# Norm chain of an attention kernel moved ahead by most of a batch, weights kept on chip and rounded in place, batch 0 prepared by halves

## The edit

The sums of batch b+2 are made in step `SUM_STEP[b]` of batch b, its inverse norms in the middle of batch b, and the layer norm and squares of batch b+3 in batch b too. Spread 0 is gone: batch 0 is done by halves (`left`, `right`: one tile of 128 rows each), with a 128 x 128 matrix of ones by blocks that sums the squares and gives each row its head's sum at once, into `acc` and `den`. All weight pieces have a place of their own in `weights` (64 KB of a partition), are loaded once and are rounded in place; the scale is made in batch 5 and all rounding comes in batches 5 to 7 (before: in batches 2 to 7, the scale in batch 2). A stacking transfer now writes 64 partitions of one operand instead of 32 partitions of both. `x` is loaded batch by batch. `warm`, `head_sum`, `xq` and the squares of batch 0 lie in buffers that are used for other things later.

```diff
-        w1q = sb("w1q", [P, KC * F], bf16)
-        w2q = sb("w2q", [P, FC * T], bf16)
+        weights = sb("weights", [P, 2 * WPIECES, WP], f32)
...
+        first = stacks[1][:, :, :, :, :].rearrange("p s h t n -> p (s h t n)").bitcast(f32)
+        first = first.rearrange("p (v s g n) -> p v s g n", v=2, s=2, g=NT)
+        sq0 = [[first[:, 0, s, g, :] for g in range(NT)] for s in range(2)]
+        v0 = [[first[:, 1, s, g, :] for g in range(NT)] for s in range(2)]
...
-        SUM_STEP = 3
-
-
-        turns = [("sums", 0, 0), ("sums", 1, 0), ("scores", 0, 0), ("scores", 0, 1)]
+
+        SUM_STEP = (3, 1, 0, 0, 0, 0)
+
+
+        turns = [("sums", 1, 0), ("scores", 0, 0), ("scores", 0, 1)]
         for b in range(B):
             for s in range(STEPS):
                 nb, ns = (b, s + 1) if s + 1 < STEPS else (b + 1, 0)
                 if nb < B:
...
-        TERNARY_V = {3: (11, 12), 4: (14, 15), 5: (1, 2), 6: (4, 5), 7: (7, 8)}
-        TERNARY_P = {2: (10,), 3: (13,), 4: (0,), 5: (3,), 6: (6,), 7: (9,)}
-        LOADS = {3: (0,), 4: (1, 2, 3), 5: (4, 5, 6), 6: (7, 8, 9)}
-        order_v = [j for b in sorted(TERNARY_V) for j in TERNARY_V[b]]
-        order_p = [j for b in sorted(TERNARY_P) for j in TERNARY_P[b]]
-
...
+        LOADS = {-1: (0, 1), 0: (2, 3, 4), 1: (5, 6, 7), 2: (8, 9, 10, 11), 3: (12, 13, 14, 15)}
+        SUMS = {0: (0, 1), 1: (2, 3, 4), 2: (5, 6, 7), 3: (8, 9, 10, 11), 4: (12, 13, 14, 15)}
+        SCALED = 5
+        TERNARY_V = {5: (0, 1, 2), 6: (5, 6, 7), 7: (11,)}
+        TERNARY_P = {5: (3, 4), 6: (8, 9, 10), 7: (12, 13, 14, 15)}
+        ROUNDED_V, ROUNDED_P = 7, 9
+
+        def rounded(j):
...
+        def nth(b, g=NT - 1):
+
+            return g + 1 if b == 0 else b + 2
+
+        def halves(b):
+            return [(0, slice(0, 1)), (1, slice(1, 2))] if b == 0 else [(NT - 1, slice(0, NT))]
+
+        def stack(eng, b, s, h, gs, signal):
+
+            for a in range(2):
+                if s == 0:
+                    src = parts[HD * h:HD * h + HD, 0:2, gs, :]
+                    src = src.rearrange("p c g n -> p c (g n)")
+                else:
+                    src = parts[HD * h:HD * h + HD, 2 + a, gs, :].rearrange("p g n -> p (g n)")
+                    src = src.unsqueeze(1).broadcast_to([HD, 2, (gs.stop - gs.start) * T])
+                dst = stacks[b % 2][64 * a:64 * a + 64, s, h, gs, :].rearrange("p g n -> p (g n)")
+                eng.dma_start(dst, src).then_inc(signal[h // 2], 16)
 
...
+            load_x(0, slice(0, 1))
...
+            load_x(B, slice(1, 2))
...
-            spread(0)
-            for j in range(2):
-                load_piece(j, False)
-            sp.wait_ge(unit_ready[1], 1)
+            for s in (1, 0):
+                parts_ready(0, s, 0)
+                for h in range(2):
+                    stack(sp, 0, s, h, slice(0, 1), stacked_first)
+            for j in LOADS[-1]:
+                load_piece(j)
+            for s in (1, 0):
+                parts_ready(0, s, 1)
+                for h in range(GH):
+                    stack(sp, 0, s, h, slice(1, 2), stacked)
             load_context(2)
-            stack(sp, 0, 0)
...
             for b in range(B):
+                if b > 0 and b + 1 < B:
+                    sp.wait_ge(probs_used, STEPS * b)
+                if b + 1 < B:
+                    load_values(b + 1)
                 if b + 3 < B:
-                    sp.wait_ge(unit_ready[1], b + 2)
+                    sp.wait_ge(unit_ready[1], nth(b + 1))
                     load_context(b + 3)
-                for j in LOADS.get(b, ()):
-                    load_piece(j, True)
+                    load_x(b + 3, slice(NT * (b + 3), NT * (b + 4)))
                 if b + 1 < B:
                     if b > 0:
                         sp.wait_ge(scores_ready, UNITS * b)
-                    stack(sp, b + 1, 0)
-                    stack(sp, b + 1, 1)
-                    if b > 0:
-                        sp.wait_ge(probs_used, STEPS * b)
-                    load_values(b + 1)
-                if b < 2:
-                    for j in range(WBUF + 8 * b, WBUF + 8 * b + 2):
-                        load_piece(j, False)
+                    for s in (1, 0):
+                        parts_ready(b + 1, s, NT - 1)
+                        for h in range(GH):
+                            stack(sp, b + 1, s, h, slice(0, NT), stacked)
                 if b + 2 < B:
                     spread(b + 2)
-                if b == 0:
-                    for j in range(WBUF + 2, WBUF + 8):
...
             own = Own(pool, pool_own, 0)
-            squares_k(0)
+            low(0, 1, halves(0)[0])
             squares_k(1)
             squares_q(1)
-            low(0, 1)
+            low(0, 1, halves(0)[1])
+            squares_k(2)
+            squares_q(2)
             for b in range(B):
-                if b + 2 < B:
-                    squares_k(b + 2)
-                    squares_q(b + 2)
-                if b == 2:
+                if b == SCALED:
                     pool.wait_ge(wsum_ready, 1)
                     nc.gpsimd.partition_all_reduce(wtot[:, :], wsum[:, :], P,
                                                    bass.bass_isa.ReduceOp.add).then_inc(wtot_ready, 1)
                 if b + 1 < B:
-                    low(b + 1, 1)
-                    low(b + 1, 0)
+                    low(b + 1, 1, halves(b + 1)[0])
+                    low(b + 1, 0, halves(b + 1)[0])
+                if b + 3 < B:
+                    squares_k(b + 3)
+                    squares_q(b + 3)
                 for j in TERNARY_P.get(b, ()):
...
+            def squares0(s, g):
+                if s == 1:
+                    act.wait_ge(ctx0_in[g], 16)
+                else:
+                    act.wait_ge(xn_ready, nth(0, g))
+                nc.scalar.activation(sq0[s][g], (xn, kin)[s][0][:, g, :], ACT.Square).then_inc(squares0_ready[s], 1)
+
+            def norm0(s, g):
+                act.wait_ge(v0_ready[s], g + 1)
+                own.add(nc.scalar.activation(rfull[s][:, g, :], v0[s][g], ACT.Ln, scale=LN_SCALE))
+                own.wait()
+                nc.scalar.activation(rfull[s][:, g, :], rfull[s][:, g, :], ACT.Exp, scale=-0.5).then_inc(y0_ready[s], 1)
 
...
             nc.scalar.preload_act_table_set("natural_log_exp_and_others")
-            rstd(0)
-            act.wait_ge(xn_ready, 1)
-            nc.scalar.activation(sq[0][:, :, :], xn[0][:, :, :], ACT.Square).then_inc(squares_ready[0], 1)
-            take_sums(0)
-            rstd(1)
-            norm_log(0)
-            norm_estimate()
-            high(0, 1)
-            high(0, 0)
+            left, right = halves(0)
+            squares0(1, 0)
+            rstd(0, left)
+            squares0(1, 1)
+            squares0(0, 0)
+            norm0(1, 0)
+            rstd(0, right)
+            norm0(0, 0)
+            high(0, 1, left)
+            squares0(0, 1)
+            high(0, 0, left)
+            for s in (1, 0):
+                act.wait_ge(low_ready[s], 1)
+                for h in (2, 3):
+                    stack(act, 0, s, h, slice(0, 1), stacked_first)
+            norm0(1, 1)
+            rstd(1, halves(1)[0])
+            norm0(0, 1)
+            high(0, 1, right)
+            high(0, 0, right)
             take_sums(1)
+            exps(0, 0)
             norm_log(1)
             norm_estimate()
-            rstd(2)
-            stack(act, 0, 1)
-            exps(0, 0)
+            rstd(2, halves(2)[0])
             exps(0, 1)
 
             for b in range(B):
+                taken = SUM_STEP[b] + 2 if b + 2 < B else STEPS
                 for step in range(2, STEPS):
-                    if step == 2 and b + 1 < B:
-                        high(b + 1, 1)
-                    if step == 3 and b + 1 < B:
-                        high(b + 1, 0)
+                    if step == taken:
+                        take_sums(b + 2)
+                    if b + 1 < B and step == (2 if b > 0 else 5):
+                        high(b + 1, 1, halves(b + 1)[0])
+                    if b + 1 < B and step == (3 if b > 0 else 6):
+                        high(b + 1, 0, halves(b + 1)[0])
+                    if step == taken + 1:
+                        norm_log(b + 2)
+                    if step == taken + 2:
+                        norm_estimate()
                     if step == 4 and b == B - 1:
                         rows_estimate(slice(0, TILES - 2))
-                    if step == 5 and b + 2 < B:
-                        take_sums(b + 2)
                     if step == 5:
                         tail_log(b, 0)
                     if step == 6:
                         tail_estimate(0)
-                        if b + 2 < B:
-                            norm_log(b + 2)
-                    if step == 7:
-                        if b + 2 < B:
-                            norm_estimate()
                         if b + 3 < B:
-                            rstd(b + 3)
```

(160 more changed lines are left out.)

182 lines of the change are left out of this document (85 added, 97 removed).

## What the kernel has to compute

```python
x = x + xattn(layernorm(x, axis=-1), ctx, ctx)      # q, k, v: (8, 256, 512), 8 heads of 32 rows
x = x + ffn(layernorm(x, axis=-1), w1, w2)

def xattn(q, k, v):                                  # per head: qh, kh, vh (32, 512)
    qn = qh / max(norm(qh, axis=-2), 1e-12)
    kn = kh / max(norm(kh, axis=-2), 1e-12)
    sm = softmax(5.0 * einsum('bhdq,bhdk->bhqk', qn, kn), axis=-1)
    return einsum('bhqk,bhdk->bhdq', sm, vh)

def bitlinear(x, w):                                 # ffn: bitlinear, exact gelu, bitlinear
    sx = 127.0 / max(max(abs(x), axis=-1), 1e-5)
    xq = clip(round(x * sx), -128, 127) / sx
    sw = 1.0 / max(mean(abs(w)), 1e-5)
    wq = clip(round(w * sw), -1, 1) / sw
    return einsum('bsd,hd->bsh', xq, wq)
```

## Where the time went without the edit

| | |
|---|---|
| median of 3 runs | 436.8 us |
| profiled execution | 434.08 us, span 432.3 us |
| TensorE busy | 342.5 us (79%) |
| VectorE busy | 300.8 us (70%) |
| ScalarE busy | 256.5 us (59%) |
| GpSimd busy | 101.6 us (23%) |
| mean granted TensorE clock | 0.909 of full |
| chain that ended last, by engine | PE 44%, DVE 17%, DMA 14%, ACT 10%, queue of SyncE 9% |
| chain, `rfull<-rc` transfers | 8% of the span |

### One profiled run, no edit

One profiled execution on the slowest core, in us unless ns is written; L12 is line 12 of the kernel. 1 busy time (PEld: TensorE's weight loads), 2 busy tenths in 40 slices (PEclk: granted clock), 3 DMA queues, 4 the chain that ended last, 5 costly groups with the idle time before them and its releaser, 6 DMA issues.

```text
span 432.3 us, 6353 instructions
## 1 busy us (share of the span) xinstructions
PE 342.5 (79%) x2216; PEld 119.5 (28%) x2216; DVE 300.8 (70%) x532; ACT 256.5 (59%) x337; POOL 101.6 (23%) x69
## 2 busy tenths in 40 slices
PE   3300496967969499669788889996899999999995
PEld 3000121211212022112112212222455555555552
DVE  5734454497563649658767378679988988988963
ACT  2121486455765486765675777878674674664651
POOL 2313041131107239127135058000010010010100
PEclk8555598969889699989899899999999999999999
DMA  7088999499434668459478478000010010010011
GB/s 281 12 236 208 300 350 264 103 364 255 96 109 96 153 153 210 105 172 268 96 216 194 119 209 205 2 3 0 0 49 26 24 49 24 24 49 24 24 51 49
DMA packets 30711, 55.88 MB, mean 129 GB/s; under 512 B 3552, under 2 KB 7648, under 8 KB 30688
## 3 DMA queue, kind: packets, MB, share of 16 engines
q1 hardware_dynamic: 30048, 54.54, 45.8%
q10 hardware_dynamic: 640, 1.05, 1.0%
HBM read 26.21 MB, written 4.19 MB: 70 GB/s over the span
## 4 chain that ended last, share of the span: by engine, by line
PE 44%; DVE 17%; DMA 14%; ACT 10%; SPq 9%; issue 5%; ACTq 2%; DVEq 0%
PE acc L675 12%; PE big L657 11%; DMA rfull<-rc 8%; PE acc L605 6%; ACT probs L464 6%; PE big L591 5%; PE den L612 5%; SPq L263 4%; SPq L299 4%; DMA wraw<-in_w_t 3%; PE den L666 3%; DVE rfull L768 2%; ACTq L263 2%; DVE sraw L757 2%; DMA stacks<-parts 1%
## 5 line engine op out<-in xcount | busy, mean ns | idle before, releaser
L464 ACT ACTIVATE probs<-big 128x1024 f32<-128x1024 f32 x128 | 123.7, 1018 | 39.0 <-PE big L591 29.4
L591 PE MATMUL big<-stacks 128*128 128x512 f16 x256 | 74.3, 408 | 66.8 <-ACT probs L464 39.9
L605 PE MATMUL acc<-probs,vin 128*32 128x512 f32 x512 | 74.9, 660 | 0.0
L532 ACT ACTIVATE stacks<-big,cs 128x512 f32<-128x512 f32 x64 | 44.1, 692 | 45.5 <-PE big L657 45.4
L612 PE MATMUL den<-probs,ones 128*32 128x512 f32 x512 | 70.6, 624 | 0.0
L657 PE MATMUL big<-w1q,probs 128*128 128x512 bf16 x256 | 62.8, 379 | 2.3 <-DVE w2q L784 1.2
L591 PEld LDWEIGHTS big<-stacks 128*128 128x128 f16 x256 | 18.4, 99 | 146.7 <-ACT probs L464 90.1
L675 PE MATMUL acc<-w2q,stacks 128*128 128x512 bf16 x256 | 57.9, 379 | 0.7 <-ACT stacks L538 0.7
L376 POOL TENSOR_TENSOR parts<-rfull,parts 128x1024 f16<-128x1024 f32 x15 | 33.9, 2264 | 82.6 <-ACT parts L447 75.9
L768 DVE SCALAR_TENSOR_TENSOR rfull<-kin,rfull 128x1024 f32<-128x1024 f32 x8 | 9.8, 1225 | 53.9 <-DMA rfull<-rc 53.9
L912 DVE TENSOR_REDUCE hmaxp<-stacks 128x1 f32<-128x1024 f32 x32 | 38.7, 1214 | 9.1 <-ACT stacks L532 9.1
(11 more groups left out here) (82 smaller groups left out, 386.7 us busy)
## 6 DMA issues: line engine op xcount, KB each, us to landing
stacks<-parts SPq DMA_DIRECT2D x120, 128.0 KB, 2.6
wraw<-in_w_t SPq DMA_DIRECT2D x26, 512.0 KB, 6.8
rfull<-rc SPq DMA_DIRECT2D x32, 256.0 KB, 4.8
kin<-in_ctx SPq DMA_DIRECT2D x8, 512.0 KB, 4.4
vin<-in_ctx_t SPq DMA_DIRECT2D x8, 512.0 KB, 4.6
out<-y_all SPq DMA_DIRECT2D x16, 256.0 KB, 2.0
y_all<-in_x SPq DMA_DIRECT2D x1, 2560.0 KB, 14.0
y_all<-in_x SPq DMA_DIRECT2D x3, 512.0 KB, 7.1
```

Source lines behind the costliest of these rows:

```text
L464: nc.scalar.activation(probs[step % 2][:, 2 * u:2 * u + 2, :], slot_of(("scores", b, e)), ACT.Exp, scale=ALPHA / OPERAND ** 2).then_inc(pr ...
L532: nc.scalar.activation(gel[par][:, bass.ts(n, T)], big[:, n, :], ACT.Gelu, scale=cs1[par][:, :]).then_inc(gelu_done, 1)
L591: mm = nc.tensor.matmul(slot_of(what)[:, j, :], stacks[b % 2][:, 1, h, g, bass.ts(c, P)], stacks[b % 2][:, 0, h, g, :], start=True, stop=True)
L605: nc.tensor.matmul(acc[HD * j:HD * j + HD, g, :], vin[b % 2][:, c, HD * h:HD * h + HD], probs[step % 2][:, j, :], start=(c == 0), stop=(c ...
```

## Expected

The bound was the chain between batches, sums of squares to rounding. First scores at 29 us, 30 for batch 0, six batches of 25.5, 22.8 for the last, 138.7 behind attention, 4.5 and 5 us allowances: 383 us, range 370 to 402.

## On the chip

Faster: a run takes 7.3% less time than it did.

The changed kernel took 401.8 us (median of 10 runs, 397.01 to 405.65), beside 433.8 us for the kernel before in its runs of the same time (10 runs, 429.84 to 438.14): ratio 0.927, 95% interval 0.922 to 0.933. The profiled execution took 402.47 us, with a span of 400.7 us; the granted TensorE clock rose from 0.909 to 0.94, and the transfers fell from 55.88 to 49.59 MB.

A forecast was written before the change was run, and what follows sets the result against it.

The forecast's parts named there:

- 5 us for weight rounding and clock: Last three batches: 5 us added for weight rounding crowded there on GpSimd and VectorE, and for a lower clock.
- first scores at 29 us: Start of attention: first scores at 29 us instead of 48.8, without a spread and with half-size work and stacking.
- the mechanism in the middle batches: Attention: sums made a batch's larger part earlier, so the spread lands before ScalarE asks; the queue's loop, about 22 us, just fits.
- the spread of 5.70 us: Between batches: the spreading transfer takes 5.70 us, entirely inside ScalarE's 3.81 us idle wait for the unit vectors.
- Six batches of 25.5 us: Attention after batch 0: six batches of 25.5 us, from 22.8, 0.9 for the sums and 1.8 for crowding transfers.
- 1.8 us a batch allowed for crowded transfers: Each of the six batches: 1.8 us for crowding transfers, with a DMA share of about 0.8 at a pitch of 25.
- The estimate for the stacks: Batch 0: first scores start after the stacking transfer, estimated at 29 us with half-size work and stacking.
- 29, 30 and two steps: Start of attention: first scores at 29 us, 30 us for batch 0, and steps of 2.85 us each.
- the allowances: Added to the 374 us sum: 4.5 us from profiled span to median, 5 us for weight rounding and lower clock.
- Behind attention 138.7 us: After attention: the 138.7 us behind it stay, making 374 us in all with attention ending near 235.
- The 4.5 us from the span to the median: Whole kernel: 4.5 us added to get from the profiled span to the median time.
- The way to the other side: Attention: weight pieces and spread crowd DMA, pitch stays 31 us, rounding ends 20 us late: 445 us; slower by over 1%: 0.04.

## Looking back

### Why the prediction was right and where it failed

The forecast was 383 us, 12.3% below the 436.8 us it started from, with a range of 370 to 402; measured were 401.8 us and a ratio of 0.927. The direction held, and so did the mechanism in the middle batches. The amount didn't: 401.8 us is at the very edge of the range, and the ratio on 436.8 us gives 405.0 us, outside it. The steps that failed are two terms of its sum: 5 us for weight rounding and clock, where the last two stretches of attention took 16.0 us more than their terms, and first scores at 29 us, which left the start 12.4 us late.

**The main cause of the gain** is that the norm chain (sums of squares, inverse norms, their spread over the partitions, unit vectors) starts earlier in each batch. With the sums of every batch put back to step 3, and all else as changed, the kernel took 426.7 us in place of 401.8: about 25 us, where the whole change gained 32. ScalarE then waited 4.7 to 5.0 us for the unit vectors in each of four batches, where the changed kernel waits for none, and one batch came 30.3 us behind the last in place of 25.2. In the same four batches of the kernel before it had waited 1.00 to 3.81 us. The 25 us are what the changed kernel loses without the early sums, and not a clean share of the 32: with the sums late its VectorE worked without a gap from the inverse norms to the unit vectors, weight sums and a row update among them, so that its new order was what came last, where VectorE of the kernel before stood 6.76 us for the spread. How much of the 25 us this order costs stays open.

The rest is the start (11.4 us won up to ScalarE's first float16 rounding for batch 2, nearly all of it kept with the sums late: 77.49 us against 88.56), and in the kernel with late sums 11.9 us won in four batches and 5.2 and 9.6 us lost in the last two stretches: 2.9 us lost in sum. The prediction named only the wait for the unit vectors. ScalarE of the kernel before also waited 4.06 to 7.10 us in each batch for the clipped sums, which VectorE made behind a row update; that wait is gone in the changed kernel, and nearly so with its sums late. It also said that the spread of 5.70 us lay entirely inside the 3.81 us that ScalarE was idle: by the trace it ran from 182.47 to 188.17 us and ScalarE was idle from 185.72 on, so 2.5 us of it did.

**Six batches of 25.5 us: held where the weights weren't rounded.** Four batches took 100.8 us, 25.2 each. TensorE was busy 23.65 and 24.25 of 25 us in two of them. Of the 1.8 us a batch allowed for crowded transfers up to 1 us was the wait for x: the distance fell to 24.1 us with x loaded at once. DMA was busy 0.98 of the time in the middle batches, more than the 0.8 estimated, without stretching them further.

**First scores at 29 us: failed by program order.** The estimate for the stacks was good: the last of their transfers for the first half of batch 0 was issued by 25.5 us, and they took 2.2 us to land. But the first scores stand behind the sums of batch 1 in TensorE's order, and those waited 13.45 us for squares of GpSimd. The squares in turn waited for the layer norm of batch 1, and that for ScalarE, which was issuing eight of the stacking transfers. ScalarE, for its part, has both float16 roundings of batch 0's second half ahead of the first exponentials. Timelines of the kernel after, ScalarE's queue and TensorE:

```profile
20.19 5.29 ACTq L282 DMA_DIRECT2D stacks<-parts  x8
...
31.27 1.93 PE L633 MATMUL big<-sq,head_of 128*32 128x512 f32 x8 [13.45 <-POOL sq L383]
33.14 1.03 PE L643 MATMUL big<-stacks 128*128 128x512 f16 x2
38.03 1.87 PE L643 MATMUL big<-stacks 128*128 128x512 f16 x4 [3.86 <-ACT sraw L465]
```

The first scores started at 33.14 us, 4.1 us late, the next at 38.03, and the first exponentials at 37.79; by ScalarE's first float16 rounding for batch 2 (forecast 64.7 us from 29, 30 and two steps; measured 77.1) it was 12.4 us. This is read from the timelines; no run took a link of it away.

**Five us for weight rounding and clock: the step that failed most.** The prediction put a small sum on the rounding crowded into three batches and overlooked the reduction of the weight sums over the partitions, which had moved from batch 2 to batch 5. Without the reduction and without GpSimd's rounding the kernel took 383.2 us in place of 401.8, so together they cost 18.6 us. That this is also the number forecast is chance: in that kernel ScalarE's first float16 rounding for batch 2 came 11.5 us behind its term, and the last two stretches, 3.4 us short of theirs, and the allowances, of which 8.6 of 9.5 us were not used, made up for it. Two mechanisms, each taken away alone:

- The sum over partitions on GpSimd is an instruction of 0.41 us after which GpSimd did nothing for 7.1 us, just ahead of the low parts of batch 6. They began 10.9 us later than without it, and with them the 16 stacking issues of 0.6 us and TensorE, which waited 6.39 us and then did eight numerator matmuls in 1.93 us in place of 1.06, the granted clock behind the wait being 0.50 (1.2 GHz). With the reduction left out the kernel took 395.1 us. The same instruction with a gap of 6.75 us stood in batch 2 before.
- GpSimd's rounding lengthened VectorE's work: clamps of weights of 0.69 us took 2.27 us, the update of a row 1.49 in place of 0.69. VectorE, busy 46.34 of 50 us in the last stretch, came to the variances so late that ScalarE waited 6.77 us. With GpSimd's rounding left out the kernel took 393.2 us. The Trainium skill, SBUF — State Buffer, section "Who interferes with whom", says that VectorE and GpSimd share a pair of ports as an exclusive lock, which a VectorE instruction in a two-port mode takes. It says that one with two SBUF inputs contends with a GpSimd instruction that reads SBUF, and not with one that only writes. It also says that whoever issues first makes the other wait in full. This case's trace agrees on the two inputs: the two-input update of y took 1.49 us beside GpSimd's rounding and 0.69 us beside none. It goes beyond the last rule: a scaling of weights that takes 0.72 us alone took 8.17 us, outlasting not only the subtraction of GpSimd that had started ahead of it but seven memsets that started after it. Here the measurement decides.

By terms, forecast against measured: up to ScalarE's first float16 rounding for batch 2, 64.7 and 77.1 us; the next four batches, 102 and 100.8; the one that holds the reduction, 25.5 and 33.8; from there to the end of attention, 42.6 and 50.3. That is 27.2 us too few. Behind attention 138.7 us stayed 138.7, as forecast. The 4.5 us from the span to the median were 1.1, and the allowance of 5 us is what was meant to hold the rounding: 383 - 4.5 - 5 + 27.2 + 1.1 = 401.8.

**The way to the other side** (transfers crowd so that batches stay at 31 us, rounding ends 20 us late: 445 us) had the right place and the wrong size: DMA was busy 0.98, and batches came 25.2 us apart and not 31; the last two stretches of attention took 3.3 and 8.8 us more than before, but GpSimd's last rounding ended at 253.0 us, 9 us ahead of the end of attention.

### What to carry to other kernels

Where an engine in program order waits each batch for a chain that another batch could have started, move the chain, and count every instruction of that order that stands ahead of the first use: here the first scores had their operands by about 28 us and started at 33.14. Work that moves off a crowded place lands in another: ask which engines it meets there, what their instructions take side by side, and whether what is moved with it (one small reduction) stands ahead of something that a whole batch waits for. A transfer that the chain of waits names is only worth its time if the engine behind it has nothing else to wait for: those of x, 10 us each in the chain, were worth up to 1 us a batch.

### What was not expected of the hardware

The reduction over partitions shows 0.41 us, and GpSimd's next instruction came 7.11 us later in the changed kernel, 6.75 us in the kernel before, and 7.23 us in the one without its rounding; the profile names no releaser. VectorE took the result 0.03 us behind the 0.41 us in that last kernel, so the gap isn't the reduction still at work on it. The Trainium skill, GPSIMD Engine Reference, section "1.1 Terminology", says that some GpSimd instructions are kernels of libraries that a configuration instruction loads by DMA at run time. Whether that fills the gap no run here shows; in the 7.1 us the profile has one DMA packet, of 0.02 MB, on the instruction queue, which carries 13 such packets in the kernel without the reduction too.

Memsets of GpSimd, which read nothing, also held VectorE: in the kernel without GpSimd's rounding one tensor_scalar of 128x1024 float32 took 8.17 us through a subtraction and seven of them, and 7.94 us in the kernel without the reduction as well; it takes 0.72 us alone.
